# Packed causal attention tiles, and a new order of the first loads and projections

### What is the reference?

```python
def attention(q, k, v):          # L0_xattn: q from layernorm(x), k = v = context; x is 8 x 128 x 512 f32
    Q = (q @ Wq.T).reshape(b, s, 8, 4, 128)      # 8 groups of 4 heads
    K = (k @ Wk.T).reshape(b, s, 8, 128)
    V = (v @ Wv.T).reshape(b, s, 8, 128)
    scores = jnp.einsum('bqhed,bkhd->bheqk', Q, K) * scale
    scores = jnp.where(jnp.tril(jnp.ones((s, s), dtype=bool)), scores, jnp.finfo(scores.dtype).min)
    attn = jnp.einsum('bheqk,bkhd->bqhed', softmax(scores), V).reshape(b, s, 4096)
    return attn @ Wd.T
x = x + tanh(g_xattn) * attention(layernorm(x), ctx, ctx)
n = layernorm(x)
Wg, Wu, Wd = ...                 # 1792 x 512 each: NF4_CODE[q] * absmax of its block of 64
x = x + tanh(g_ffn) * ((silu(n @ Wg.T) * (n @ Wu.T)) @ Wd.T)
```

### What does the change do?

The keys and queries of each head are split at 64. The low 64 queries of a head see only the low 64 keys, so two heads share one product and one tile of 64 key columns; the high queries of two heads share one tile of 128 columns. A group's scores take 384 columns and not 512, and so do the softmax work, the turns (three instead of four) and the copy of the turned probabilities. The product with V becomes one of 256 columns over all keys, and two of 128 columns that each use half the partitions (64 keys), one on rows 0 to 63, the other on rows 64 to 127 with a second copy of V's low rows (v_low). Its result crosses two banks. The context and the first two quarter blocks of K are loaded before the tokens; V's first piece is loaded and projected right behind K and ahead of q 0; the projection of q 2 takes the place that V had; the first chunk of codes comes later; four idle-filling products are put within K's projection, and nine instead of twelve in front. The counts that share out ScalarE's and VectorE's work are new.

```diff
     return [(name, 1) for name in "kv" if SECOND[name] == s] + ([("q", s + 1)] if s + 1 < NG else [])
 
 
-PROJECTIONS = [("k", 0), ("q", 0), ("q", 1), ("v", 0), ("q", 2)] + [what for s in range(2, NG) for what in projected_in(s)]
+PROJECTIONS = [("k", 0), ("v", 0), ("q", 0), ("q", 1), ("q", 2)] + [what for s in range(2, NG) for what in projected_in(s)]
 PIECES = PROJECTIONS[:5] + [p for s in range(2, NG + 1) for p in projected_in(s) + [("d", s - 2)]] + [("d", NG - 1)]
 RING = 4
 HALVES = (slice(0, KT // 2), slice(KT // 2, KT))
 LEFT_RIGHT = (slice(0, D - P), slice(D - P, D))
 TURNS = (slice(0, 1), slice(1, KT))
-TURN_AT = 1
+
+BLOCKS_ALONE = 2
 
 
 WIDTHS = (512, 512, 512, 256)
...
 CHUNK_PART = [0 if g < 2 else 1 if g < 8 else 2 for g in GROUP_OF]
 
 REUSED_BY = GROUP_OF.index(4)
-WARM_UP, WARM_BETWEEN = 12, 6
+WARM_UP, WARM_IN_FIRST, WARM_BETWEEN = 9, 4, 6
 
 
 
...
 
 SLOTS = NG + 2
 
+
+
+HALF = S // 2
+PAIRS = NE // 2
+LOW_TILES = [slice(i * HALF, (i + 1) * HALF) for i in range(PAIRS)]
+HIGH_TILES = [slice((i + 1) * P, (i + 2) * P) for i in range(PAIRS)]
+SCORE_COLUMNS = PAIRS * HALF + PAIRS * P
+
 ACT_STEPS = [(c, part) for c in range(CHUNKS) for part in ACT_PARTS]
 DVE_STEPS = [(0, "hold")] + [step for c in range(CHUNKS + 1) for step in
                              ((c, "sum"), (c - 1, "scale"), (c + 1, "hold"), (c, "total")) if 0 <= step[0] < CHUNKS]
...
         DVE_STEPS.insert(DVE_STEPS.index((CHUNK_PART.index(part), "scale")), (part, "spread"))
 
 
-ACT_COUNTS = (0, 4, 0, 0, 0, 4, 0, 0, 2, 0, 2, 1, 0, 3, 3, 1, 3, 0, 1, 2, 2, 0, 3, 3,
-    1, 3, 0, 3, 3, 0, 0, 3, 2, 0, 1, 2, 2, 4, 0, 3, 0, 5, 4, 2, 4, 1, 2, 3,
-    2)
-DVE_COUNTS = (0, 0, 0, 2, 1, 1, 3, 2, 2, 5, 4, 4, 2, 6, 2, 8, 2, 3, 2, 1, 0, 0, 0, 4,
-    2, 0, 6, 6, 6, 4, 8)
+ACT_COUNTS = (0, 1, 0, 1, 3, 0, 2, 0, 0, 3, 1, 0, 0, 2, 5, 1, 2, 0, 5, 0, 0, 0, 3, 5, 0, 2, 0, 4, 0, 2, 0, 3, 2,
+    0, 1, 1, 3, 5, 0, 6, 2, 4, 2, 4, 2, 0, 3, 3)
+DVE_COUNTS = (0, 0, 0, 2, 2, 0, 4, 0, 3, 2, 3, 7, 7, 0, 5, 3, 3, 4, 2, 2, 2, 2, 0, 0, 1, 7, 5, 7, 2, 2)
 
 
 def shares(counts, steps):
...
 
 
 
-LOADS = "xtpcppppppscpppccppppcpcpppsppcppcppcppppcppcpppcpcpppcpppcccccscc"
+LOADS = "tbbxpppcppppcpppcspppcpcpppcpppscpppcppcpppcpppcppcppcppcppccccsccc"
 
 
 def build(nc, x, ctx_t, weights, ff_q, gate_scales, up_scales, down_scales, out):
...
         def sem(name):
             return stack.enter_context(nc.semaphore(name))
 
-        banks = [stack.enter_context(nc.psum_tensor(f"bank{i}", [P, D], F32)) for i in range(8)]
-        proj_ps, s_ps, pt_ps, o_ps, y_ps = banks[0:3], banks[3], banks[4], banks[5], banks[6]
+        banks = [stack.enter_context(nc.psum_tensor(f"bank{i}", [P, D], F32)) for i in range(6)]
+
+        o_ps = stack.enter_context(nc.psum_tensor("o_ps", [P, 2 * D], F32))
+        o_low, o_high = D - P, D - P + (D + P) // 2
+        banks += [o_ps[:, i * D:(i + 1) * D] for i in range(2)]
+        proj_ps, s_ps, pt_ps, y_ps = banks[0:3], banks[3], banks[4], banks[5]
         down_ps = (banks[3], banks[5])
         last_ps, xn_ps = banks[0:2], (banks[7], banks[2])
         g_ps, u_ps, ht_ps, y2_ps = banks[0:2], (banks[3], banks[5]), (banks[2], banks[4]), banks[7]
...
         ctx = sb("ctx", [P, KT, S])
         k_t = sb("k_t", [P, NG, S])
         v = sb("v", [P, NG, P])
-        q_t = [sb(f"q_t{i}", [P, NE, S]) for i in range(2)]
-        prob = [sb(f"prob{i}", [P, NE, S]) for i in range(2)]
-        p_t = sb("p_t", [P, NE, S])
+        v_low = sb("v_low", [P, NG, P])
+        q_t = [sb(f"q_t{i}", [P, 2, NE, HALF]) for i in range(2)]
+        prob = [sb(f"prob{i}", [P, SCORE_COLUMNS]) for i in range(2)]
+        p_t = sb("p_t", [P, SCORE_COLUMNS])
         o_t = [sb(f"o_t{i}", [P, NE, S]) for i in range(2)]
         bias, rsum, rinv = ([sb(f"{n}{i}", [P, NE]) for i in range(2)] for n in ("bias", "rsum", "rinv"))
 
...
 
         @block.sync
         def _(sp):
+            def load_block(e):
+                sp.dma_start(piece[0][:, e, :], weights[0][0][:, e * D:(e + 1) * D]).then_inc(block_in[e], 16)
+
             def load_half_piece(n, half):
-                if n == 0:
-
-                    for e in (2 * half, 2 * half + 1):
-                        cols = slice((e - 2 * half) * D, (e - 2 * half + 1) * D)
-                        sp.dma_start(piece[0][:, e, :], weights[0][half][:, cols]).then_inc(block_in[e], 16)
-                    return
                 if n >= RING and half == 0:
                     sp.wait_ge(piece_used, n - RING + 1)
                 sp.dma_start(flat(piece[n % RING][:, HALVES[half], :]), weights[n][half][:, 0:PIECE // 2]
...
                 for row in range(ROWS):
                     sp.dma_start(absmax[row:P:QUADRANT, at:at + n], scales[row][:, :]).then_inc(absmax_in[part], 16)
 
-            half_pieces, chunks, groups = iter(range(2 * len(PIECES))), iter(range(CHUNKS)), iter(range(len(SCALE_PARTS)))
+            half_pieces, chunks, groups = iter(range(1, 2 * len(PIECES))), iter(range(CHUNKS)), iter(range(len(SCALE_PARTS)))
+            blocks = iter(range(BLOCKS_ALONE))
             for what in LOADS:
                 if what == "t":
                     sp.dma_start(flat(ctx[:, :, :]), ctx_t[:, 0:KT * S]).then_inc(ctx_in, 16)
+                elif what == "b":
+                    load_block(next(blocks))
                 elif what == "p":
                     load_half_piece(*divmod(next(half_pieces), 2))
                 elif what == "c":
...
                                     pattern=[[-1, P]], channel_multiplier=1).then_inc(ident_done, 1)
             pool.wait_ge(mask_zero, 1)
 
-            nc.gpsimd.affine_select(out=mask[:, :], in_=mask[:, :], compare_op=ALU.is_ge, fill=MASKED, base=0,
-                                    pattern=[[-1, P]], channel_multiplier=1).then_inc(mask_done, 1)
+            pool.wait_ge(ident_done, 1)
+            for first in (0, HALF):
+                if first:
+                    pool.wait_ge(mask_done, 1)
+                rows = slice(first, first + HALF)
+                nc.gpsimd.affine_select(out=mask[rows, HALF:P], in_=mask[rows, HALF:P], compare_op=ALU.is_ge, fill=MASKED,
+                                        base=0, pattern=[[-1, HALF]], channel_multiplier=1).then_inc(mask_done, 1)
+            pool.wait_ge(mask_done, 2)
             for first, last, at in SCALE_PARTS[:2]:
                 nc.gpsimd.memset(absmax[:, at:at + last - first], 0.0).then_inc(absmax_zero, 1)
             pool.wait_ge(half_set, 1)
...
                 name, g = what
                 n = PROJECTIONS.index(what)
                 act.wait_ge(piece_used, PIECES.index(what) + 1)
-                if name == "v":
-                    dst = v[:, g * NE:(g + 1) * NE, :]
-                elif name == "k":
-                    dst = k_t[:, g * NE:(g + 1) * NE, :]
-                else:
+                src = proj_ps[n % 3]
+                if name == "q":
                     if g >= 2:
                         act.wait_ge(s_done, g - 1)
-                    dst = q_t[g % 2][:, :, :]
-                nc.scalar.activation(flat(dst), proj_ps[n % 3][:, :], ACT.Copy).then_inc(proj_copied, 1)
+                    dst = q_t[g % 2][:, :, :, :].rearrange("p h e n -> p e h n")
+                    nc.scalar.activation(dst, src[:, :].rearrange("p (e h n) -> p e h n", e=NE, h=2), ACT.Copy).then_inc(proj_copied, 1)
+                    return
+                if name == "v":
+                    nc.scalar.activation(flat(v_low[HALF:P, g * NE:(g + 1) * NE, :]), src[0:HALF, :], ACT.Copy).then_inc(v_low_done, 1)
+                dst = (v if name == "v" else k_t)[:, g * NE:(g + 1) * NE, :]
+                nc.scalar.activation(flat(dst), src[:, :], ACT.Copy).then_inc(proj_copied, 1)
 
             def exps(g):
                 i = g % 2
-                for e in range(NE):
-                    act.wait_ge(bias_done, NE * g + e + 1)
-                    ins = nc.scalar.activation(prob[i][:, e, :], prob[i][:, e, :], ACT.Exp, bias=bias[i][:, e:e + 1],
-                                               scale=-1.0, accum_out=rsum[i][:, e:e + 1])
+                for t, cols in enumerate(LOW_TILES + HIGH_TILES):
+                    act.wait_ge(bias_done, NE * g + t + 1)
+                    ins = nc.scalar.activation(prob[i][:, cols], prob[i][:, cols], ACT.Exp, bias=bias[i][:, t:t + 1],
+                                               scale=-1.0, accum_out=rsum[i][:, t:t + 1])
                 ins.then_inc(exp_done, 1)
 
             def p_copy(g):
                 act.wait_ge(p_turned, g + 1)
                 if g >= 1:
                     act.wait_ge(o_done, g)
-                nc.scalar.activation(flat(p_t[:, :, :]), pt_ps[:, :], ACT.Copy).then_inc(p_t_done, 1)
+                nc.scalar.activation(p_t[:, :], pt_ps[:, 0:SCORE_COLUMNS], ACT.Copy).then_inc(p_t_done, 1)
 
             def o_copy(g):
                 act.wait_ge(o_done, g + 1)
                 if g >= 2:
```

(72 more changed lines are left out.)

### What did one profiled run look like?

How to read it: one execution, slowest core, us unless ns; L and a number is a source line. 1 busy time by engine, 2 the same in 40 slices (tenths; PEclk the granted TensorE clock), 3 DMA queues, 4 the chain that set the end, 5 groups by cost and what they waited for, 6 DMA issues and landing times.

```text
span 143.4 us, 2055 instructions; the slowest of 8 cores (141.7 to 143.4 us)
## 1 busy us (share of the span) xinstructions
PE 135.0 (94%) x674; PEld 92.8 (65%) x674; DVE 112.9 (79%) x191; ACT 114.5 (80%) x191; POOL 5.7 (4%) x13
## 2 busy tenths in 40 slices
PE   5767999999999999999999999999999999999990
PEld 5667997788759958855957846447644454774450
DVE  0413008897979999999969979899997999999952
ACT  4048118999999978999999999998499989999300
POOL 8400000000000000000000000000200000000000
PEclk9996999999999999999999999999999999999999
DMA  4999999999999999999999999999940000000002
GB/s 131 217 293 322 327 339 327 323 359 344 336 338 315 337 300 327 346 321 348 322 338 314 350 345 327 337 321 334 307 171 9 0 0 0 0 0 0 0 0 73
DMA packets 9833, 34.05 MB, mean 237 GB/s; under 512 B 1104, under 2 KB 1360, under 8 KB 9688
## 3 DMA queue, kind: packets, MB, share of 16 engines
q1 hardware_dynamic: 9824, 33.94, 72.9%
HBM read 33.67 MB, written 0.26 MB: 237 GB/s over the span
## 4 chain that ended last, share of the span: by engine, by line
PE 81%; ACT 7%; DMA 6%; SPq 1%; issue 1%; DVE 1%; DVEq 0%
PE bank L586 21%; PE bank L643 17%; PE bank L619 17%; PE bank L705 8%; DMA piece<-weights 6%; PE bank L596 5%; PE bank L611 4%; PE bank L632 2%; PE bank L573 2%; ACT prob L337 2%; PE bank L604 2%; ACT bent L313 2%; ACT line L313 1%; PE bank L651 1%; PE bank L657 1%
## 5 line engine op out<-in xcount | busy, mean ns | idle before, releaser
L429 DVE SCALAR_TENSOR_TENSOR line<-line,held 128x1024 f32<-128x1024 f32 x21 | 25.7, 1223 | 7.1 <-ACT held L313 6.7
L586 PE MATMUL bank<-xn_t,piece 128*128 128x128 f32 x256 | 29.9, 275 | 0.0
L586 PEld LDWEIGHTS bank<-xn_t,piece 128*128 128x128 f32 x256 | 29.3, 192 | 0.5 <-issue 0.5
L619 PE MATMUL bank<-piece,o_t 128*128 128x512 f32 x56 | 26.3, 592 | 0.0
L446 DVE SCALAR_TENSOR_TENSOR ff_w<-line,absmax 128x1024 f32<-128x1024 f32 x21 | 25.6, 1219 | 0.2
L433 DVE SCALAR_TENSOR_TENSOR line<-line,bent 128x1024 f32<-128x1024 f32 x21 | 25.6, 1218 | 0.0
L643 PE MATMUL bank<-ff_w,xn_t 128*128 128x512 f32 (+1 forms) x64 | 24.6, 540 | 0.0
L313 ACT ACTIVATE held<-held 128x1024 f32<-128x1024 f32 x21 | 22.2, 1059 | 1.0 <-DVE held L425 1.0
L313 ACT ACTIVATE bent<-ff_w 128x1024 f32<-128x1024 int32 x21 | 22.2, 1059 | 0.6 <-DMA ff_w<-ff_q 0.6
L313 ACT ACTIVATE line<-ff_w 128x1024 f32<-128x1024 int32 x21 | 22.2, 1059 | 0.0
L313 ACT ACTIVATE bent<-bent 128x1024 f32<-128x1024 f32 x21 | 22.2, 1058 | 0.0
(11 more groups left out here) (58 smaller groups left out, 116.2 us busy)
## 6 DMA issues: line engine op xcount, KB each, us to landing
piece<-weights SPq DMA_DIRECT2D x38, 512.0 KB, 12.1
ff_w<-ff_q SPq DMA_DIRECT2D x21, 512.0 KB, 13.3
piece<-weights SPq DMA_DIRECT2D x4, 256.0 KB, 7.0
absmax<-down_scales SPq DMA_DIRECT2D x1, 1024.0 KB, 21.2
xs<-x SPq DMA_DIRECT2D x1, 257.0 KB, 3.3
ctx<-ctx_t SPq DMA_DIRECT2D x1, 256.0 KB, 3.8
out<-xs SPq DMA_DIRECT2D x1, 192.0 KB, 1.9
absmax<-up_scales SPq DMA_DIRECT2D x2, 40.0 KB
```

What stands on the lines that cost most here:

```text
L429: nc.vector.scalar_tensor_tensor(total, total, CEILING, held[c % 2][:, :], ALU.min, ALU.add).then_inc(summed, 1)
L586: mm = nc.tensor.matmul(bank[:, e * P:(e + 1) * P], w[:, e, k * P:(k + 1) * P], tokens[:, k, :], start=(k == 0), stop=(k == KT - 1))
L619: mm = nc.tensor.matmul(y_ps[:, :], o_t[g % 2][:, e, :], piece[i % RING][:, e, :], start=(g == 0 and e == 0), stop=(g == NG - 2 and e == N ...
```

### What were the times without the change?

| what | before |
|---|---|
| median of 3 runs | 144.68 us (144.29 to 144.96) |
| span of the profiled execution, slowest core | 143.4 us |
| spans of the 8 cores | 141.7 to 143.4 us |
| PE (TensorE matmul) busy | 135.0 us, 94% |
| DVE (VectorE) busy | 112.9 us, 79% |
| ACT (ScalarE) busy | 114.5 us, 80% |
| moved by DMA | 34.05 MB, 20 to 100 us at 320 to 342 GB/s, none from 110 to 130 us |
| PE's idle time by cause | 3.1 us for weight pieces (2 waits), 1.5 us for the identity, 0.3 us for a copied q |
| PE's granted clock | 0.83 of full speed from 10 to 20 us, 1.00 elsewhere |

### Did it help?

The edit cost 1.7% of the run time.

The changed kernel takes 147.49 us as the median of four runs (146.59 to 148.24), beside 144.71 us for the kernel before on the same chip: a ratio of 1.017 (95% interval 1.013 to 1.021). It is slower, by 2.5 us by this ratio and 2.8 us between the medians. The profiled executions show 2.0 us of it: spans of 145.4 and 143.4 us.

What follows compares the result with a forecast made beforehand. TensorE was taken to bound the kernel: about 2 us at the start plus 2.4 us over eight groups, some 4.4 us, cut to some 2.7 us by VectorE's dequantisation at the end; 142.0 us, range 140.0 to 144.3 us.

Steps and rivals of the forecast that it cites:

- The start: K's second half no longer waits behind a chunk of codes; K done at about 12 us, about 2 us won.
- The DMA and clock part: K's second half waits for DMA until 11.60 us, then runs 3.5 us at half pace under a lowered clock.
- Each group: Attention on TensorE: turns, scores and V products together save 0.3 us a group, 2.4 us over eight.
- The turns: Each group: three turns instead of four save 0.11 us of 0.44.
- The scores: Each group: 384 columns instead of 512 save up to 0.22 us of 0.89.
- narrow products pay for their weight loads: Each group: if so, only the saving on the turns is left.
- The products with V: Each group: save up to 0.2 us of 0.86, only if the two half-height products overlap.
- The end: Last chunk of weights: VectorE's dequantisation sets the end, some 2.7 us earlier than before.
- The slack: Last chunk before the change: VectorE finishes at 137.7 us, TensorE is ready at about 138.2 us, half a microsecond.
- VectorE's saving: VectorE's own attention work shrinks by little, about 1.5 us.
- The way to a slower kernel: Later chunks push VectorE's backlog back, narrow and half-height products gain nothing, last chunk 1.5 us later: 146.2 us; slower, chance 0.07.

Runs made afterwards that it cites:

- the packing: Score tiles, softmax, turns, V products and second V copy of the change, with loads, projections and shares of the kernel before: 146.38 us, 1.008 of before.

### Why was the prediction wrong?

Predicted were 142.0 us (140.0 to 144.3 us), with a chance of 0.84 of a faster kernel; measured were 147.49 us, 1.7% slower than before. The main cause lies at the end, and a second one in every group. The kernel is bound by two chains at once, and the change lengthened both.

**The main cause: the new work shares, which go with the reordered start, leave two more VectorE dequantisation steps behind the layer norm, 32 and not 30.** The two take 2.3 us, and the last chunk of weights is ready 2.25 us later. With them the feed-forward part takes 39.5 us from its first product to the last additions, 37.76 us before. That is 1.75 us of the 2.0 us between the profiled spans. Each of the three kernels measured with the new shares has 39.5 to 39.6 us there, and each one with the old shares 37.76 us, with and without the packing, the reorder, and a chunk of work. The loads, V ahead of the first queries and the new shares, with the attention of before, cost 1.2% (0.9 to 1.5%). Giving the changed kernel its old shares from the fourth softmax on brought 37.76 us back, and TensorE then waited 2.6 us for turned probabilities ahead of it: 148.03 us. So the steps can't simply be put back: V ahead of the first queries leaves ScalarE less room ahead of the first turned probabilities, and the codes land later. How the loss divides between these two stays open. A kernel with V first and codes and shares as before waited 4.0 us at that one place. That no other list would recover both is not shown, and none was searched for.

**The start: "about 2 us won".** The DMA and clock part was right: K's second half began at 10.92 us and took 2.05 us, where it had taken 3.67 us at a granted clock of 0.83. Wrong was to count this as time won at the end. Of 2.3 us won at the end of K (12.97 us and not 15.27 us) 0.65 us were left when the turns were done: TensorE waited 0.31 us for half a piece of V and 0.32 us for the copy of the turned tokens, and turned the tokens (0.44 us) behind K and not within it; the other 0.6 us were not traced. TensorE finished the third q's projection and the first turns 0.65 us earlier (at 30.84 us, where the third q alone had ended at 31.49 us), then waited 0.81 us for ScalarE, and the third group's scores began at 32.87 us, 32.83 us before. I had asked what TensorE waits for and not what ScalarE and VectorE would do meanwhile: the first softmax came at 24.50 us and not at 21.56 us, the first codes at 16.15 us and not at 9.83 us.

**Each group: "0.3 us a group, 2.4 us over eight".** A slot grew by 0.08 us. The turns saved 0.11 us, as said. The scores saved nothing: 8 starts take 0.89 us whether a product has 64 or 128 columns, 0.111 us each. By the 0.43 us of a 512-column start (four in 1.72 us), 64 columns would take 0.054 us, so that something else than columns paces them. The Trainium skill, "TensorE: Matmul & The Clock Gate", section LDWEIGHTS (loading the stationary operand), says that a weight load's time goes with the columns of the loaded tile. For 128 of them the figure in that section gives an estimate of 107 ns. The trace's 111 ns a start is near it; that the load is what paces the start is not shown, as no run changed the loaded tile alone. The prediction had named this case ("narrow products pay for their weight loads") and priced it for the scores only as a possibility.

The products with V saved 0.01 us, and the output products behind them became 0.19 us longer, a term that the sum didn't have. With the low products on all partitions, everything else of the packing unchanged, the packing's ratio went from 1.008 (1.005 to 1.012) to 1.001 (0.998 to 1.005), so the change between full and half height is what makes the packing a loss: in one group half height gained 0.02 us on the low products and lost 0.10 us ahead of them and 0.10 us behind. The Trainium skill, "TensorEngine Tiling (Array Packing)", section Key Properties, says that changing the tiling mode drains the engine; the trace agrees, with 2.77 us and 2.59 us from V's wide product through the output products, with and without half-height products.

**The end: "set by VectorE's dequantisation, some 2.7 us earlier than before".** That VectorE would set the end was right: it writes the last chunk until 139.97 us, and TensorE takes it up at 140.12 us. The size had the wrong sign: 2.25 us later. The slack, said to be half a microsecond, was rightly seen as small: the last chunk was done at 137.73 us, and TensorE came to it at about 138.1 us, an estimate from the 6.87 us between starts that the same 16 products took one stage earlier, counted from 131.21 us. VectorE's saving was about right too (2.1 us busy, 1.5 us said). But I let VectorE's work slide forward as if it were a queue. Its program has a fixed order, and a cut of 4 us of work from an early chunk of the changed kernel left its time where it was (1.016 and 1.017 with before). What VectorE has saved it waits out, unless the lists move steps across.

**The way to a slower kernel** that the prediction named (later chunks push VectorE's backlog back, narrow and half-height products gain nothing, the last chunk lands 1.5 us later) came true in what it measured: the last chunk came 2.25 us later. Its price, 146.2 us, was near; its chance, 0.07, was not. Its mechanism was only in part right: a backlog alone would have shrunk with 4 us less work, and the time did not. The diff rewrote both lists of shares, and the prediction took their effect as zero, without a reason. This term is where its account of the end failed. The sum of the steps ahead of the layer norm, 56 before and 54 after, could have been read from the diff.

### What carries over to other kernels?

Where two engines' work is interleaved by a fixed list, count the steps on either side of each point where they meet, ahead of and behind the change: what is left behind the last one sets the end, and work saved earlier doesn't move it. An earlier start of the busiest engine was worth nothing here, since the engines that feed it started later.

The f32 products here started every 0.111 us with 64 columns and with 128, so that cutting columns from 128 to 64 gave nothing, and three turns for four gave 0.11 us. Price a switch to products on part of the partitions with the full-height products behind it, not only by its own rows.

### What did the hardware show beside this?

A wait of 4.0 us of TensorE was followed by a lower clock. In the kernel with V first and the old shares, cores 6 and 0 had the same wait, here with the granted clock in windows (busy times by engine, then PEclk, DMA share, GB/s), core 6 first:

```profile
36.00:40.00 4.00, 3.85 (x12) 2.82 (x13) 1.13 (x2) 1.83 (x4) 0.00 (x0) 0.50 1.00 358
40.00:45.00 5.00, 5.00 (x37) 5.00 (x37) 4.97 (x14) 3.53 (x11) 0.00 (x0) 0.78 0.66 236
45.00:50.00 5.00, 5.00 (x18) 2.61 (x18) 2.96 (x3) 5.00 (x8) 0.00 (x0) 1.00 0.86 226
```

```profile
36.00:40.00 4.00, 3.22 (x11) 2.34 (x12) 1.74 (x3) 2.20 (x5) 0.00 (x0) 0.65 1.01 343
40.00:45.00 5.00, 5.00 (x39) 4.70 (x39) 4.73 (x14) 4.44 (x13) 0.00 (x0) 0.91 0.66 238
45.00:50.00 5.00, 5.00 (x14) 2.28 (x13) 3.86 (x4) 5.00 (x7) 0.00 (x0) 0.81 0.75 234
```

Behind the wait the clock fell to 0.50 of full speed (1.2 GHz) on core 6 and was back at 1.00 by 45 us; on core 0 its mean settled at 0.81, between the two levels, and stayed there from 45 us to 150 us, for a span of 171.3 us and not 150.5 us. The kernel before, on the same chip, had no run above 146.32 us. That the wait brought the lasting lower clock about is not shown: on another chip a single run of the kernel before took 169.1 us, and on a third the two kernels with a chunk cut and the old shares had two to four cores at 0.83 to 0.85 in 2 of 5 and 3 of 4 executions, though in their profiled executions, at 1.00, TensorE never waited longer than 1.8 us at a time for turned probabilities. But here all five runs had it. It is a reason to look at the granted clock of every core before a large loss is put down to the waits alone.
